# Four score triples and their exponentials placed among the QKV pieces of a two-layer kernel

**Trace summary.** One profiled execution on the slowest core, in us unless ns is written; L12 is line 12 of the kernel. 1 busy time (PEld: TensorE's weight loads), 2 busy tenths in 40 slices (PEclk: granted clock), 3 DMA queues, 4 the chain that ended last, 5 costly groups with the idle time before them and its releaser, 6 DMA issues.

```text
span 578.1 us, 10367 instructions
## 1 busy us (share of the span) xinstructions
PE 522.1 (90%) x3865; PEld 164.9 (29%) x3865; DVE 461.7 (80%) x587; ACT 495.4 (86%) x515; POOL 73.9 (13%) x95
## 2 busy tenths in 40 slices
PE   6999997577899999999999999999999999999986
PEld 6538996432111111111111111111111112121212
DVE  6699993752789897989788897998988978979822
ACT  2288774257979999999999999999999999999993
POOL 6257776200000000000000000000000000000000
PEclk9997999688979999999999999999999999999999
DMA  8324675216100000000000000000000000001000
GB/s 251 114 59 136 176 180 104 73 28 165 27 1 7 5 1 6 1 6 1 7 0 6 1 6 1 7 3 2 6 1 6 1 6 1 6 1 42 3 23 20
DMA packets 17170, 21.52 MB, mean 37 GB/s; under 512 B 3260, under 2 KB 10206, under 8 KB 17120
## 3 DMA queue, kind: packets, MB, share of 16 engines
q1 hardware_dynamic: 15648, 18.29, 11.8%
q0 software_dynamic: 1472, 2.56, 1.8%
HBM read 12.51 MB, written 3.60 MB: 28 GB/s over the span
## 4 chain that ended last, share of the span: by engine, by line
PE 35%; ACT 33%; issue 20%; DVE 8%; DMA 2%; POOL 1%; ACTq 0%; SPq 0%; DVEq 0%; POOLq 0%
ACT probs L640 29%; PE psum L1353 13%; PE psum L1393 7%; PE psum L1202 3%; PE psum L1188 3%; PE psum L1439 2%; PE psum L1441 1%; DVE region_q L965 1%; DVE stats L671 1%; DVE xn L682 1%; PE psum L1427 1%; DVE region_q L953 1%; PE psum L1247 1%; DMA region_q<-in_expert_w 1%; PE psum L1265 1%
## 5 line engine op out<-in xcount | busy, mean ns | idle before, releaser
L640 ACT ACTIVATE probs<-psum 128x1536 f32<-128x1536 f32 x312 | 422.1, 1522 | 15.4 <-PE psum L1393 15.1
L1353 PE MATMUL psum<-probs,v_aug 128*9 128x512 f32 x1868 | 253.3, 600 | 0.0
L1393 PE MATMUL psum<-region_k 32*128 32x512 f16 x1024 | 140.2, 387 | 29.2 <-ACT probs L640 26.5
L965 DVE SCALAR_TENSOR_TENSOR region_q<-region_q 128x1536 f32<-128x1536 f32 x90 | 157.2, 1747 | 1.1
L1393 PEld LDWEIGHTS psum<-region_k 32*128 32x128 f16 x1024 | 31.6, 91 | 271.2 <-ACT probs L640 247.5
L953 DVE TENSOR_SCALAR region_q<-psum 128x512 int32<-128x512 f32 x90 | 61.8, 686 | 22.5 <-PE psum L1393 22.4
L971 DVE SCALAR_TENSOR_TENSOR wkv_in<-region_q 128x1536 f32<-128x1536 f32 x30 | 52.5, 1750 | 0.0
L1353 PEld LDWEIGHTS psum<-probs,v_aug 128*9 128x9 f32 x1868 | 29.0, 88 | 71.3 <-issue 59.0
L1353 PE MATMUL psum<-wkv_in,v_aug 128*9 128x512 f32 x180 | 31.1, 594 | 0.0
L959 DVE TENSOR_SCALAR region_q<-region_q 128x1536 int32<-128x1536 int32 x30 | 28.8, 960 | 2.1
L961 DVE TENSOR_SCALAR region_q<-region_q 128x1536 int32<-128x1536 int32 x30 | 28.8, 960 | 1.0
(11 more groups left out here) (185 smaller groups left out, 391.0 us busy)
## 6 DMA issues: line engine op xcount, KB each, us to landing
region_q<-in_expert_w SPq DMA_DIRECT2D x23, 256.0 KB
region_k<-wkv_in SPq DMA_DIRECT2D x18, 128.0 KB, 2.6
region_q<-in_expert_w SPq DMA_DIRECT2D x1, 2048.0 KB, 9.8
xs<-in_x SPq DMA_DIRECT2D x4, 256.0 KB, 3.9
rows<-xn SPq DMA_DIRECT2D x4, 256.0 KB, 5.9
region_k<-row_const SPq DMA_DIRECT2D x2, 512.0 KB, 9.0
buf_b<-moe SPq DMA_DIRECT2D x4, 256.0 KB, 3.7
xn<-y_work SPq DMA_DIRECT2D x60, 16.0 KB
```

Source lines behind the costliest of these rows:

```text
L640: act.activation(pair_probs[:, s:s + w, :], psum[:, b:b + w, :], ACT.Exp, scale=math.log(2.0) / UNIT).then_inc(S["exps_done"], 1)
L965: step(dve.scalar_tensor_tensor(v_sum, v_sum if i else v_mant, EXP_POLY[i], v_mant, ALU.add, ALU.mult))
L1353: return pe.matmul(bank[6 + k % 2][32 * h:32 * h + HD + 1, :], v_aug[:, kt, HG * (k % G) + h, :], p, start=(kt == 0), stop=(kt == (KM if k ...
L1393: return pe.matmul(bank[b], k_stack[rows, g, P * kt:P * (kt + 1)], q_stack[rows, g, r * CH:(r + 1) * CH], start=True, stop=True)
```

**Timings so far.**

| | us |
|---|---|
| median of 3 runs (577.52 to 581.86) | 579.29 |
| the profiled execution, its own time | 579.81 |
| its span in the profile | 578.1 |
| ScalarE busy | 495.4 (86%) |
| TensorE busy | 522.1 (90%) |
| VectorE busy | 461.7 (80%) |
| ScalarE in the 312 exponentials of L640 | 422.1 |
| ScalarE idle just ahead of them | 15.4 |

**Computes.**

```python
x = x + _L0_attn_ref(xn, ...) + _L0_ffn_ref(xn, ...)
xn = _layernorm(x, axis=-1)
x = x + _L1_attn_ref(xn, L1_attn_w_qkv, L1_attn_w_out) + _L1_ffn_ref(xn, ...)

def _L1_attn_ref(x, w_qkv, w_out):          # 16 heads of 8
    q, k, v = jnp.split(x @ w_qkv, 3, axis=-1)
    q, k, v = (heads(q), heads(k), heads(v))
    att = jnp.einsum('bhqd,bhkd->bhqk', q, k) * scale
    att = jax.nn.softmax(att, axis=-1)
    y = jnp.einsum('bhqk,bhkd->bhqd', att, v)
    return y.transpose(0, 2, 1, 3).reshape(b, t, c) @ w_out
```

**Modification.** The first four triples (`EARLY = 4`) use banks 0 to 2 alone. Their scores and exponentials stand in the programs of TensorE and ScalarE among the pieces of the last two quarters, whose Q and K products have banks of their own choice from 0, 1, 3, 4 and 5. Transposes of the second layer use bank 5. VectorE interleaves adding the experts' rows, statistics, normalising, low pieces and the shift, with the first quarter's pieces and shift ahead of the later quarters' pieces. SyncE stacks a high piece as soon as it is there. The copy of the second quarter's V moves from ScalarE to VectorE, the flag is read by ScalarE ahead of exponential 16 and not 11, and two of the first group's score tiles for VectorE stand one unit later.

```diff
-    V_FIRST = (6, 7, 8, 10, 11, 12)
-    FLAG_EXP = 11
+    V_FIRST = (6, 7, 8, 10, 12, 13)
+    FLAG_EXP = 16
+    EARLY = 4
+    KEY_BANK = (0, 3, 3, 5)
+    QUERY_BANK = (1, 4, 4, 3)
+    NORM_BANK = (6, 6, 6, 7)
...
+        def score_bank(n):
+            return 0 if n < EARLY else W * ((n - EARLY + 1) % 2)
...
# SyncE: high pieces stacked first
             for j in range(NC):
+                c = slice(CH * j, CH * (j + 1))
+                sp.wait_ge(S["high_ready"], 2 * j + 1)
+                stack(1, 0, c, k_first_in[j], (0,))
+                if j == 0:
+                    sp.wait_ge(S["high_ready"], 2)
+                    stack(0, 0, c, q_first_in, (0,))
                 sp.wait_ge(S["piece_ready"], 2 * j + 1)
-                stack(1, 0, slice(CH * j, CH * (j + 1)), k_first_in[j])
+                stack(1, 0, c, k_first_in[j], (1,))
...
# ScalarE
-            for n in range(FLAG_EXP):
+            copy_turned(0)
+            split(0, 1)
+            copy_turned(1)
+            split(0, 0)
+            copy_first_v()
+            split(1, 1)
+            split(1, 0)
+            copy_turned(2)
+            exps(0)
+            split(2, 1)
+            split(2, 0)
+            exps(1)
+            copy_turned(3)
+            exps(2)
+            split(3, 1)
+            split(3, 0)
+            for n in range(3, FLAG_EXP):
                 exps(n)
...
# VectorE
+            add_moe(0)
+            row_stats(0)
+            row_sums(0)
+            add_moe(1)
+            row_stats(1)
+            normalise(0, 1)
+            row_sums(1)
+            add_moe(2)
+            row_stats(2)
+            normalise(1, 1)
             low_piece(0, 1)
+            row_sums(2)
             low_piece(0, 0)
-            low_piece(1, 1)
-            low_piece(1, 0)
             norm_max(0)
             norm_best(1)
-            low_piece(2, 1)
+            add_moe(3)
             dve.wait_ge(S["flag_mm"], 1)
...
+            normalise(2, 1)
             dve.wait_ge(S["shift_mm"], 1)
...
             shift_rows(0, slice(0, CH))
...
+            low_piece(1, 1)
+            low_piece(1, 0)
+            row_stats(3)
+            row_sums(3)
+            norm_max(1)
+            low_piece(2, 1)
+            normalise(3, 1)
+            low_piece(2, 0)
+            copy_v(1)
             norm_max(2)
+            low_piece(3, 1)
+            low_piece(3, 0)
             norm_max(3)
             norm_best(NC)
...
# TensorE
             def scores(n):
                 if n == 0:
                     pe.wait_ge(S["shifted"], 1)
-                if n == 1:
                     pe.wait_ge(S["v_aug_ready"], 1)
-                if n >= 2:
+                if 1 <= n < EARLY:
+                    pe.wait_ge(S["exps_done"], n)
+                if n == EARLY:
+                    pe.wait_ge(S["piece_ready"], 2 * NC)
+                if n > EARLY:
                     pe.wait_ge(S["exps_done"], n - 1)
...
+            pe.wait_ge(S["x1_ready"], 1)
+            fill(10)
+            transposes(0, 1)
+            keys_out(0)
+            queries_out(0)
+            transposes(1, 1)
+            values(0)
+            norms(0)
+            keys_out(1)
+            bound(1)
+            queries_out(1)
+            pe.wait_ge(S["bound_ready"], 1)
+            pe.matmul(bank[7][:, P:P + 1], third[:, :], flagf[:, :], start=True, stop=True).then_inc(S["shift_mm"], 1)
+            transposes(2, 1)
+            scores(0)
+            keys_out(2)
+            queries_out(2)
+            norms(1)
+            scores(1)
+            values(1)
+            norms(2)
+            transposes(3, 1)
+            scores(2)
+            keys_out(3)
+            queries_out(3)
+
             unit = (0, 0, False)
-            for n in range(BRANCH + 2):
+            for n in range(3, BRANCH + 2):
+                if n == EARLY:
+                    norms(NC - 1)
```

More of the change, by code:

```diff
@@ L254, in two_layer_kernel, with qk_bank @@
         assert BRANCH * W == tiles_before((NQ - 1) * G)
+        def score_bank(n):
+            return 0 if n < EARLY else W * ((n - EARLY + 1) % 2)
+        def qk_bank(s, j):
+            return bank[KEY_BANK[j] if s else QUERY_BANK[j]]
         def tile_at(m):
@@ L318, in _, with stack @@
                              moe_t[:, TPC * j:TPC * (j + 1), :]).then_inc(moe_in[j], 16)
-            def stack(s, g, c, done):
+            def stack(s, g, c, done, pieces=(0, 1)):
                 for b, k in ((0, 0), (1, s), (2, 1 - s)):
-                    sp.dma_start(stacks[s][b::NB, g, c], piece[HG * HD * g:HG * HD * (g + 1), s, k, c]).then_inc(done, 16)
+                    if k in pieces:
+                        sp.dma_start(stacks[s][b::NB, g, c], piece[HG * HD * g:HG * HD * (g + 1), s, k, c]).then_inc(done, 16)
             for j in range(NC):
+                c = slice(CH * j, CH * (j + 1))
[4 more added lines that the diff above has]
+                    stack(0, 0, c, q_first_in, (0,))
                 sp.wait_ge(S["piece_ready"], 2 * j + 1)
-                stack(1, 0, slice(CH * j, CH * (j + 1)), k_first_in[j])
+                stack(1, 0, c, k_first_in[j], (1,))
                 if j == 0:
                     sp.wait_ge(S["piece_ready"], 2)
-                    stack(0, 0, slice(0, CH), q_first_in)
+                    stack(0, 0, c, q_first_in, (1,))
             sp.wait_ge(S["piece_ready"], 2 * NC)
@@ L595, in copy_turned, with copy_first_v, split @@
                 act.wait_ge(S["xT_mm"], NC + j + 1)
[L596 to L603, removed]
-            act.activation(probe[:, :], decay[:, :], ACT.Exp).then_inc(S["probed"], 1)
[L606 to L621, removed]
+                act.activation(xnT[:, 1 + CH * j:1 + CH * (j + 1)], bank[5], ACT.Copy).then_inc(S["xT_ready"], 1)
+            def copy_first_v():
+                act.wait_ge(S["v2_mm"], 1)
+                act.wait_ge(S["v_ones"], 1)
+                act.activation(v_aug[:, 0:TPC, :, 0:HD], bank[2].rearrange("p (t h d) -> p t h d", t=TPC, h=H),
+                               ACT.Copy).then_inc(S["v_aug_ready"], 1)
+            def split(j, s):
+                if s and j >= 2:
+                    act.wait_ge(S["norm_mm"], 2 * (j - 1))
+                act.wait_ge(S["k2_mm" if s else "q_mm"], j + 1)
+                act.activation(piece[:, s, 0, CH * j:CH * (j + 1)], qk_bank(s, j), ACT.Copy, scale=SPLIT[s]).then_inc(S["high_ready"], 1)
+                act.activation(sq[:, j % 2, s, :], qk_bank(s, j), ACT.Square).then_inc(S["sq_ready"], 1)
+            act.activation(probe[:, :], decay[:, :], ACT.Exp).then_inc(S["probed"], 1)
             def gate(j):
@@ L638, in exps @@
                     act.wait_ge(S["pv_mm"], products_at(W * (n - PR) + W - 1) + 1)
-                b, s, w = W * (n % 2), W * (n % PR), min(W, ALL - W * n)
+                b, s, w = score_bank(n), W * (n % PR), min(W, ALL - W * n)
                 act.activation(pair_probs[:, s:s + w, :], psum[:, b:b + w, :], ACT.Exp,
                                scale=math.log(2.0) / UNIT).then_inc(S["exps_done"], 1)
-            for n in range(FLAG_EXP):
+            copy_turned(0)
[15 more added lines that the diff above has]
+            for n in range(3, FLAG_EXP):
                 exps(n)
@@ L669, in tile_stats, with row_stats, row_sums @@
             def tile_stats(j):
+                row_stats(j)
+                row_sums(j)
+            def row_stats(j):
                 for t in range(TPC * j, TPC * j + TPC):
                     step(dve.bn_stats(stats[:, t, :], xs[:, t, :]))
+            def row_sums(j):
                 settle()
@@ L816, in _, with add_moe @@
                 step(dve.tensor_tensor(xj, xj, bank[2 + j], ALU.add))
-            for j in range(NC):
+            def add_moe(j):
                 xj = xs[:, TPC * j:TPC * (j + 1), :].rearrange("p n c -> p (n c)")
@@ L823, in _ @@
                 dve.sem_inc(S["x1_ready"], 1)
[L824 to L827, removed]
             def norm_max(j):
                 dve.wait_ge(S["norm_mm"], 2 * j + 2)
-                dve.tensor_reduce(nmax[:, j:j + 1], bank[(5, 6, 7, 6)[j]][0:64, :], AX.X, ALU.max).then_inc(S["norms_read"], 1)
+                dve.tensor_reduce(nmax[:, j:j + 1], bank[NORM_BANK[j]][0:64, :], AX.X, ALU.max).then_inc(S["norms_read"], 1)
             def norm_best(n):
@@ L840, in low_piece @@
                 dve.wait_ge(S["sq_ready"], 2 * j + 2 - s)
-                dve.scalar_tensor_tensor(piece[:, s, 1, c], bank[2 + s], SPLIT[s], piece[:, s, 0, c],
+                dve.scalar_tensor_tensor(piece[:, s, 1, c], qk_bank(s, j), SPLIT[s], piece[:, s, 0, c],
                                          ALU.mult, ALU.subtract).then_inc(S["piece_ready"], 1)
-            low_piece(0, 1)
-            low_piece(0, 0)
-            low_piece(1, 1)
-            low_piece(1, 0)
-            norm_max(0)
-            norm_best(1)
-            low_piece(2, 1)
[L851 to L858, removed]
             def shift_rows(g, c):
```

(81 more changed lines are left out.)

**Effect.** Change in run time: -0.74%.

| | before | after |
|---|---|---|
| median of 7 runs each, us | 578.26 | 574.05 |
| lowest and highest, us | 576.14, 581.86 | 573.63, 575.63 |
| the profiled execution, its own time | 579.81 | 573.89 |
| its span in the profile | 578.1 | 572.2 |
| ScalarE in the 312 exponentials | 422.1 | 422.2 |

The ratio is 0.9926, with a 95% interval of 0.9903 to 0.9949: 4.2 us or 0.7% faster. The profiled execution of the kernel before was one of its slower ones, so the two spans differ by more, 5.9 us.

A forecast was written before the change was run, and what follows sets the result against it. ScalarE was taken to bound the kernel from its first exponential; 121.5 plus 11.0 of work plus 1.4 of stalls put the fifth near 133.9 against 137.2, a 3.3 us gain, so 576.0 us, range 571.5 to 580.5.

The forecast's parts named there:

- What bounds the stretch: ScalarE is slack ahead of the first exponential (11.73 busy of 20.60 us) and bounds the kernel from there, 422.1 us.
- When the first exponential starts: First quarter's chain on VectorE: second low piece near 116, maximum near 117, shift near 120.5, first exponential near 121.5 us.
- From the first to the fifth exponential: On ScalarE, four exponentials (5.6 us), nine other steps (5.4) and stalls (1.4) put the fifth near 133.9 us.
- The nine pieces, squares and copies: ScalarE's other work up to the fifth exponential, about 0.6 us each, 5.4 us in all.
- the stalls: 1.4 us added up to the fifth exponential, for early triples sharing banks and last transposes waiting for VectorE's normalising.
- That the end follows the fifth exponential: Bringing the fifth exponential forward brings the kernel's end forward by nearly as much; the gain is 3.3 us.
- That the first group's later score tiles cost nothing, as VectorE has room there: In the first group, the score tiles placed later for VectorE cost nothing, because VectorE has room.
- The way to the other side: TensorE, fuller or with its slow stretch around 162 us longer or moved, falls behind: 582 us; slower by over 1%: 0.09.

**Why the prediction came close, and which steps of it missed.**

The main cause: the kernel became 4.2 us faster (578.26 to 574.05) because ScalarE begins its 422 us of exponentials 12.5 us earlier and does three of them between the last two quarters' pieces, where it had been waiting; the fifth starts 7.1 us earlier. With those three put back behind the pieces, and all else of the change kept, the kernel took 580.4 us; in runs at equal granted clock that place is worth 4.1 us. With all four quarters normalised on VectorE ahead of the first quarter's low pieces, as before the change, it took 579.9 us. So neither half of the early start showed a gain without the other, in kernels that both kept the change's new order of VectorE's first group. That new order gave part of the gain back: with the order of the kernel before, and the early part kept, it took 571.1 us, a ratio of 0.9876 (0.9844 to 0.9908) to the kernel before, or about 7.1 us, against 0.9926 for the change as made. That is 2.9 us by medians, 2.7 to 2.9 between one run of it and three of the change as made at the same granted clock, and 2.1 if each kernel is set against the runs of the kernel before that were taken beside it.

Point by point:

- **What bounds the stretch.** The prediction read ScalarE as having slack ahead of the first exponential and as the limit from there on. The first half held: its busy time between 111 and 131.6 us rose from 11.73 to 17.35 us. The second half missed in the first 50 us: ScalarE stopped for 5.49 us at 162 us, behind TensorE and that behind VectorE. From the 42nd exponential on it held: from there to the end took 383.5 to 384.1 us in the profiles of all eight kernels.
- **When the first exponential starts.** It put the maximum of the first quarter's norms near 117, its shift near 120.5 and the first exponential near 121.5 us; they came at 115.07, 118.25 and 119.12. The term was too late by 2.4 us, from its first link on: the second low piece, put near 116, was made at 114.46. Up to 1.5 us of this may not be the change's doing: the stretch itself began 1.5 us earlier (first copy at 109.66 against 111.15 us), and that start varies by 2.7 us between kernels with nearly the same work ahead of it.
- **From the first to the fifth exponential.** It forecast 12.4 us; measured 130.1 - 119.12 = 11.0. The order of the work was right. The nine pieces, squares and copies had been counted at 0.6 us each, which is how long one takes, but they follow each other at 0.5 us (112.78, 113.28, 113.75 in ScalarE's rows), and the stalls were 0.8 and not 1.4 us. Together with the step above the gain at the fifth exponential was 7.1 us (5.6 counted from the first copy) and not 3.3.
- **That the end follows the fifth exponential.** "By nearly as much" missed: of 7.3 us at the seventh exponential 5.4 were left at the 42nd. Counted from the first copy, the lead at the seventh is 5.8 us, and with 1.9 given back 3.9 are left, close to the 4.2 us of the medians.
- **That the first group's later score tiles cost nothing, as VectorE has room there.** The step that failed is the room. VectorE's chain from its first read of scores to the first division was 23.3 us long, with 1.65 us of waiting for the channel-mix product in it, and ScalarE's stop ended with it; with the early start and the old order it was 20.25 us and the stop was gone. Doing 1.75 us more on VectorE there made the kernel 1.3 us slower, and moving the division forward by itself made it no faster (574.2 us). The two later tiles by themselves are not shown to cost anything: VectorE reads both without idle time ahead. What the prediction left out is the rest of the reorder, the mix step and the shifts. VectorE is 80% busy over the span, but 23.02 of 26.00 us between 142 and 168 us. Even that share does not tell the two orders apart, as with the old order it was 23.24 us; the length of the chain does.
- **The way to the other side.** It named TensorE's slow stretch near 162 us, longer or moved. Such a stretch came, 1.90 us for eight products of 1.05, but only after TensorE's 4.06 us wait for VectorE, so it did not start the stop. The kernel before had its own there (granted clock 0.74 between 155 and 168 us, 0.81 after).

The time lay 2 us under the 576.0 us predicted, and it came so near by some luck, because two misses pulled opposite ways: the gain at the start was undervalued by 3.8 us, and what the first group gives back (1.9 us between the seventh and the 42nd exponential in the two traces) was not foreseen. Half of the 2 us is the starting point: against 578.26 us, the kernel before in more runs, and not 579.29, the measured gain is 4.2 us where 3.3 were forecast.

**What to carry to other kernels.**

When the start of a long bound stage is pulled forward, look for the engine that feeds its first group, count its work there in a chain and not as a share of the span, and keep the order that has no wait in that chain; here a reorder of VectorE's first group that went with the early start cost 2 to 3 of about 7 us. VectorE was busy for 23.02 of 26.00 us where ScalarE stopped, and for 23.24 where it did not, so the busy share alone would not have shown it. Before moving one item forward, ask what the same engine owes next: moving the first division forward only moved TensorE's wait to VectorE's next read of scores. And try the parts of such a change singly: neither half of the early start showed a gain without the other, and the costly part came out only when it was undone alone.

**What the runs showed of the hardware.**

TensorE's clock differed between the kernels of this stretch. In the kernel after the change, behind 4.06 us of waiting, the eight products at 164.98 us took 1.90 us and not 1.05, its lower level of 1.2 GHz instead of 2.4; the next eight, at 167.77, took 1.90 as well, and those at 170.21 took 1.05 again. The granted clock of 155 to 168 us was 0.81; with VectorE's first group in its old order, and no such wait, it was 1.00. The Trainium skill, "TensorE: Matmul & The Clock Gate", section "What's actually happening", says that "the default state is throttled, and activity releases the throttle"; these rows agree. In the kernel before the change the products are slow as well, behind a wait of only 1.25 us:

```profile
158.78 1.03 PE L1393 MATMUL psum<-region_k 32*128 32x512 f16 x4 [1.25 <-DVE region_q L953]
159.74 1.90 PE L1353 MATMUL psum<-probs,v_aug 128*9 128x512 f32 x8
```

With the early start and the old first group the same wait of 1.25 us, at 153.82, was followed by products of 1.05 us. So the wait by itself does not tell which level comes.

Between 111 and 131.6 us the granted clock was 1.00 after, 0.92 before, 0.84 with the three exponentials put back behind the pieces and 0.83 with all quarters normalised first. No run here changed the clock alone, so its share is argued, except where runs are compared at equal granted clock.

VectorE and GpSimd held each other up. In the kernel after, GpSimd's 128x512 multiply at 158.34 ran beside VectorE's two integer steps at 158.11 and 159.10; the multiply took 1.62 us and the second integer step 1.68. In the profile with the old first group, where the two do not meet, they took 1.04 and 0.96. The Trainium skill, "GPSIMD Engine Reference", section "1. Specifications", says that GpSimd's SBUF interfaces are shared with VectorE; the trace agrees, with 0.6 to 0.7 us lost on each side. Taken back from their ends, the multiply would start at 158.92 and the second integer step at 159.82, each close to the end of what the other engine was doing (159.06 and 159.96); this estimate from the rows fits waiting for one another, and no run tests it.
